# Block-diagonal feature weights as one load, small constants as one load, three plus eight more filler matmuls, new slots in every order table

### Which function is being tuned?

```python
def feature_map(x, w, b):                       # per head, 16 -> 32 features
    z = einsum('nshd,ed->nshe', x, w) + b
    return concatenate([exp(z), exp(-z)], -1)

# self attention; n = query, m = key
q, k, v = einsum of layernorm(x) with query_proj, key_proj, value_proj
attn = softmax(einsum('bnkh,bmhk->bnhm', q, k) / sqrt(16), axis=1)
x = x + einsum('bnhv,dhv->bnd', einsum('bnhm,bmhv->bnhv', attn, v), output_proj)
# cross attention on the context c
fv = fk = feature_map(c); fq = feature_map(layernorm(x))
x = x + softmax(fq fk^T / 16, -1) fv @ fc_w.T + fc_b
# feed-forward
y = layernorm(x); y_prev = y shifted by one token
r = sigmoid((mu_r*y + (1-mu_r)*y_prev) W_r.T)
k = (mu_k*y + (1-mu_k)*y_prev) W_k.T
x = x + r * (square(relu(k)) W_v.T)
```

### What was edited?

Four things are changed. The feature weights come from memory as one array with the zeros between the blocks in it, in one transfer: before, GpSimd cleared the tile and eight transfers of 2 KB wrote the blocks. The feature bias, its signs, the mixing factors and the signs of the first q and k come as one array of 10 columns, in one early transfer in the place of the early `signs` one: before, there were four. There are three more fillers of one matmul each at the start, and eight more (14 in place of 6) after the last self attention. All slots are new, of which the diff shows those of the start, of the second half of the first q and k, and some of the end.

```diff
 FIRST = [
-    ("warm", (0, 2), dict(pe=-521)),
-    ("warm", (1, 2), dict(pe=-455)),
-    ("warm", (2, 2), dict(pe=-2489)),
-    ("ln1", (0,), dict(dve=-2718, pool=-2445, do=-2442)),
-    ("ln1", (1,), dict(dve=-2447, pool=-2435, do=-2442)),
-    ("cut", ("first",), dict(act=-1290, dve=-1301)),
-    ("cut", ("qk",), dict(act=-2394, dve=-2442)),
-    ("t1", (0,), dict(dve=-2405, pe=-38, act=-2372)),
-    ("t1", (1,), dict(pe=-35, act=-2325, dve=-2390)),
-    ("first", (0,), dict(pe=-29, act=-55, dve=-49)),
-    ("first", (1,), dict(pe=-18, act=-33, dve=0)),
-    ("qk", (0, 0), dict(dve=-448, sp=-676, pe=-35, act=-447)),
-    ("qk", (0, 1), dict(pe=-35, act=-141, dve=-119, sp=-484)),
-    ("cut", ("v0",), dict(act=-61, dve=-7)),
-    ("cut", ("v1",), dict(act=22, pool=25)),
-    ("ld", (1,), dict(sp=-145)),
-    ("load", ("o",), dict(sp=-2085)),
-    ("ld", (2,), dict(sp=-136)),
-    ("load", ("x1",), dict(sp=-373)),
-    ("load", ("fc",), dict(sp=-452)),
-    ("load", ("rest",), dict(sp=142)),
-    ("load", ("feat",), dict(sp=-89)),
-    ("v", (0, 0), dict(pe=24, act=22)),
-    ("v", (0, 1), dict(pe=22, dve=24)),
-    ("v", (0, 2), dict(pe=-2, act=9)),
-    ("v", (0, 3), dict(pe=37, dve=30)),
+    ("warm", (0, 2), dict(pe=-2864)),
+    ("warm", (1, 2), dict(pe=-59)),
+    ("warm", (2, 2), dict(pe=-393)),
+    ("ln1", (0,), dict(dve=-2796, pool=-2776, do=-2729)),
+    ("ln1", (1,), dict(dve=-2730, pool=-2768, do=-2729)),
+    ("cut", ("first",), dict(act=-990, dve=-983)),
+    ("cut", ("qk",), dict(act=-2613, dve=-2650)),
+    ("t1", (0,), dict(dve=-2679, pe=-109, act=-2674)),
+    ("t1", (1,), dict(pe=-74, act=-1076, dve=-2625)),
+    ("first", (0,), dict(pe=-40, act=-67, dve=-40)),
+    ("first", (1,), dict(pe=-11, act=-25, dve=-24)),
+    ("qk", (0, 0), dict(dve=-629, sp=-628, pe=-52, act=-626)),
+    ("qk", (0, 1), dict(pe=-26, act=-142, dve=-303, sp=-302)),
+    ("cut", ("v0",), dict(act=-595, dve=-574)),
+    ("cut", ("v1",), dict(act=-242, pool=-37)),
+    ("ld", (1,), dict(sp=-301)),
+    ("load", ("o",), dict(sp=-2065)),
+    ("ld", (2,), dict(sp=-290)),
+    ("load", ("x1",), dict(sp=-679)),
+    ("load", ("fc",), dict(sp=-305)),
+    ("load", ("rest",), dict(sp=47)),
+    ("load", ("feat",), dict(sp=-634)),
+    ("v", (0, 0), dict(pe=25, act=26)),
+    ("v", (0, 1), dict(pe=17, dve=14)),
+    ("v", (0, 2), dict(pe=-11, act=-10)),
+    ("v", (0, 3), dict(pe=39, dve=39)),
 ]
 
 ONCE = [
-    ("cut", ("o",), dict(act=3, pool=33)),
-    ("cut", ("fc",), dict(act=244, pool=247)),
-    ("feat", (), dict(sp=90, dve=87, act=83)),
-    ("kf", (0,), dict(pe=97, act=102)),
-    ("kf", (1,), dict(pe=143, act=169)),
-    ("warm", (3, 1), dict(pe=3236)),
-    ("warm", (4, 1), dict(pe=4144)),
-    ("warm", (5, 1), dict(pe=1621)),
-    ("warm", (6, 1), dict(pe=2929)),
-    ("warm", (7, 1), dict(pe=2667)),
-    ("warm", (8, 1), dict(pe=4467)),
+    ("cut", ("o",), dict(act=6, pool=29)),
+    ("cut", ("fc",), dict(act=251, pool=251)),
+    ("feat", (), dict(sp=105, dve=78, act=79)),
+    ("kf", (0,), dict(pe=117, act=129)),
+    ("kf", (1,), dict(pe=154, act=157)),
+    ("warm", (3, 1), dict(pe=3871)),
+    ("warm", (4, 1), dict(pe=3099)),
+    ("warm", (5, 1), dict(pe=3101)),
+    ("warm", (6, 1), dict(pe=1890)),
+    ("warm", (7, 1), dict(pe=2436)),
+    ("warm", (8, 1), dict(pe=1403)),
+    ("warm", (9, 1), dict(pe=2699)),
+    ("warm", (10, 1), dict(pe=2079)),
+    ("warm", (11, 1), dict(pe=2305)),
+    ("warm", (12, 1), dict(pe=2071)),
+    ("warm", (13, 1), dict(pe=1583)),
+    ("warm", (14, 1), dict(pe=2859)),
+    ("warm", (15, 1), dict(pe=3342)),
+    ("warm", (16, 1), dict(pe=4490)),
+    ("warm", (-1, 1), dict(pe=-1193)),
+    ("warm", (-2, 1), dict(pe=-622)),
+    ("warm", (-3, 1), dict(pe=-777)),
 ]
 
-ATTENTION = dict(scores=12, weigh=43, max=(10, 11), exp=(15, 15, 17, 18), rsum=25, scale=12, ot_hi=38, ot_lo=43)
+ATTENTION = dict(scores=11, weigh=42, max=(11, 12), exp=(15, 15, 17, 17), rsum=27, scale=12, ot_hi=38, ot_lo=44)
 PLAN
...
-    ("qk", 0, (1, 0), dict(pe=-3, act=-4, dve=3, sp=19)),
-    ("ld", 0, (4,), dict(sp=86)),
-    ("qk", 0, (1, 1), dict(pe=25, act=45, dve=43, sp=63)),
-    ("ld", 0, (3,), dict(sp=65)),
+    ("qk", 0, (1, 0), dict(pe=2, act=0, dve=5, sp=-3)),
+    ("ld", 0, (4,), dict(sp=121)),
+    ("qk", 0, (1, 1), dict(pe=22, act=37, dve=46, sp=120)),
+    ("ld", 0, (3,), dict(sp=53)),
...
 LAST
...
-    ("xs", (0,), dict(pe=1693)),
-    ("xs", (1,), dict(pe=1724)),
-    ("z", (1,), dict(pe=1708)),
-    ("pt", (0, 0), dict(pe=2332, act=956)),
-    ("xs", (2,), dict(pe=2174)),
-    ("xs", (3,), dict(pe=2281)),
-    ("pt", (3, 1), dict(pe=2381, act=1465)),
-    ("pv", (1,), dict(pe=3252)),
-    ("fc", (1,), dict(pe=3277, dve=1545)),
-    ("fr", (0,), dict(pe=4337, act=4372)),
+    ("xs", (0,), dict(pe=1062)),
+    ("xs", (1,), dict(pe=2084)),
+    ("z", (1,), dict(pe=2091)),
+    ("pt", (0, 0), dict(pe=2310, act=923)),
+    ("xs", (2,), dict(pe=2246)),
+    ("xs", (3,), dict(pe=2310)),
+    ("pt", (3, 1), dict(pe=2643, act=1453)),
+    ("pv", (1,), dict(pe=3462)),
+    ("fc", (1,), dict(pe=3501, dve=1579)),
+    ("fr", (0,), dict(pe=4998, act=4995)),
...
@@ -362,7 +373,7 @@
     return [sum(uses[u][0] == MISC_BANKS + i for u in units) for i in range(S_BANKS)]
 
 
-def build(nc, x, ctx_t, wqk, wv, wo, fm_t, fm_b, wfc, fc_b, wffn, mu, ident, sign, signs, wfirst, out):
+def build(nc, x, ctx_t, wqk, wv, wo, fm, small, wfc, fc_b, wffn, ident, wfirst, out):
     order = orders()
     uses = bank_uses(order["pe"])
     used_before = banks_before_scores(order["pe"], uses)
@@ -384,12 +395,11 @@
         wffn_sb = sb("wffn_sb", [P, 3, DC, D])
         fm_sb = sb("fm_sb", [P, 2, 4, 2, KD])
         fm_hi, fm_lo = sb("fm_hi", [P, 2, P], F32R), sb("fm_lo", [P, 2, P], F32R)
-        fmb = sb("fmb", [P, 1])
         fcb = sb("fcb", [P, D])
-        mu_sb = sb("mu_sb", [P, 2, DC])
         id_sb = sb("id_sb", [P, P])
-        sign_sb = sb("sign_sb", [P, 1])
-        signs_sb = sb("signs_sb", [P, 2, 2])
+        small_sb = sb("small_sb", [P, 10])
+        fmb, sign_sb = small_sb[:, 0:1], small_sb[:, 1:2]
+        mu_sb, signs_sb = (small_sb[:, at:at + 4].rearrange("p (i j) -> p i j", i=2) for at in (2, 6))
         power = sb("power", [P, 2])
 
         xn = [sb("xn1", [P, 2, D]), sb("xn23", [P, 2, D])]
@@ -447,7 +457,7 @@
 
         x_in, x_half_in = [sem(f"x_in{b}") for b in range(B)], sem("x_half_in")
         wqk_in, wv_in, wo_in, wfc_in, id_in = (sem(f"{n}_in") for n in ("wqk", "wv", "wo", "wfc", "id"))
-        fm_zero, fm_in, ctx_in, post_in = sem("fm_zero"), sem("fm_in"), sem("ctx_in"), sem("post_in")
+        fm_in, ctx_in, post_in = sem("fm_in"), sem("ctx_in"), sem("post_in")
         stack_in = [[sem(f"{o}_stack_in{i}") for i in range(STACK)] for o in "qk"]
         stack_out = [[sem(f"{o}_parts_out{c}") for c in range(2)] for o in "qk"]
         res_out = [sem(f"res_out{i}") for i in range(2)]
@@ -458,7 +468,7 @@
         consts_set, zeros_set, fm_ready, fm_cut = sem("consts_set"), sem("zeros_set"), sem("fm_ready"), sem("fm_cut")
         cut_hi = {w: sem(f"{w}_hi_cut") for w in ("first", "qk", "v0", "v1", "fc", "o")}
         cut_lo = {w: sem(f"{w}_lo_cut") for w in ("first", "qk", "v0", "v1", "fc", "o")}
-        signs_in, first_in, first_hi = sem("signs_in"), sem("first_in"), sem("first_hi")
+        small_in, first_in, first_hi = sem("small_in"), sem("first_in"), sem("first_hi")
 
         var_ready = [sem("var_ready1"), sem("var_ready23")]
         rstd_ready = [sem("rstd_ready1"), sem("rstd_ready23")]
@@ -564,7 +574,7 @@
             sp.dma_start(id_sb[:], ident).then_inc(id_in, 16)
             sp.dma_start(first_raw, wfirst).then_inc(first_in, 16)
             sp.dma_start(wqk_raw, wqk).then_inc(wqk_in, 16)
-            sp.dma_start(signs_sb[:], signs).then_inc(signs_in, 16)
+            sp.dma_start(small_sb[:], small).then_inc(small_in, 16)
             sp.dma_start(wv_raw, wv).then_inc(wv_in, 16)
 
             def load(b, what):
@@ -577,20 +587,13 @@
                     sp.dma_start(wfc_raw[:], wfc).then_inc(wfc_in, 16)
                 elif what == "feat":
                     sp.dma_start(ctx_sb[:], ctx_t).then_inc(ctx_in, 16)
-                    sp.dma_start(sign_sb[:], sign).then_inc(fm_in, 16)
-                    sp.dma_start(fmb[:, :], bass.AP(fm_b.tensor, 0, [[0, 8], [1, KD], [1, 1]])).then_inc(fm_in, 16)
-
-                    sp.wait_ge(fm_zero, 1)
-                    for h in range(8):
-                        sp.dma_start(fm_sb[h * KD:(h + 1) * KD, h // 4, h % 4, :, :],
-                                     bass.AP(fm_t.tensor, 0, [[KD, KD], [0, 2], [1, KD]])).then_inc(fm_in, 16)
+                    sp.dma_start(fm_sb[:], fm).then_inc(fm_in, 16)
                 elif what == "x1":
                     sp.dma_start(x_sb[:, NT:2 * NT, :], xv[:, NT:2 * NT, :]).then_inc(x_in[1], 16)
                 else:
                     for n in range(2, X_RING):
```

(234 more changed lines are left out.)

105 lines of the change are left out of this document (25 added, 80 removed).

### Where does the old version spend its time?

How to read it: one execution, slowest core, us unless ns; L and a number is a source line. 1 busy time by engine, 2 the same in 40 slices (tenths; PEclk the granted TensorE clock), 3 DMA queues, 4 the chain that set the end, 5 groups by cost and what they waited for, 6 DMA issues and landing times.

```text
span 462.1 us, 8164 instructions
## 1 busy us (share of the span) xinstructions
PE 435.8 (94%) x2716; PEld 273.7 (59%) x2716; DVE 374.8 (81%) x689; ACT 299.3 (65%) x732; POOL 135.7 (29%) x181
## 2 busy tenths in 40 slices
...
GB/s 284 184 222 246 153 47 0 48 136 138 223 53 48 0 1 48 115 182 32 197 0 2 159 3 45 160 137 90 140 1 24 94 1 1 0 42 5 2 1 45
DMA packets 22561, 38.23 MB, mean 83 GB/s; under 512 B 2808, under 2 KB 7160, under 8 KB 22392
## 3 DMA queue, kind: packets, MB, share of 16 engines
...
## 4 chain that ended last, share of the span: by engine, by line
PE 78%; DVE 8%; ACT 4%; issue 3%; DMA 3%; SPq 2%; POOL 1%; ACTq 0%; DVEq 0%; POOLq 0%
PE av_bank L720 21%; PE m_bank L652 10%; PE s_pair L706 7%; PE m_bank L656 7%; PE m_bank L868 3%; PE m_bank L772 3%; PE m_bank L856 3%; ACT e_sb L959 3%; PE m_bank L793 2%; PE m_bank L928 2%; DVE nmax L1158 2%; PE m_bank L737 2%; PE m_bank L917 2%; PE m_bank L939 2%; PE m_bank L756 1%
## 5 line engine op out<-in xcount | busy, mean ns | idle before, releaser
L959 ACT ACTIVATE e_sb<-s_pair,nmax 128x512 f32<-128x512 f32 x256 | 173.4, 690 | 49.5 <-DVE nmax L1158 49.2
L1158 DVE TENSOR_REDUCE nmax<-s_pair 128x2 f32<-128x1024 f32 x128 | 152.6, 1212 | 12.7 <-PE s_pair L706 12.3
L720 PE MATMUL av_bank<-e_sb,v_sb 128*64 128x512 f32 x512 | 125.1, 609 | 3.1 <-POOL v_sb L1430 2.8
L1430 POOL TENSOR_TENSOR v_sb<-v_sb,rsum 128x256 f32<-128x256 f32 x64 | 39.7, 621 | 210.2 <-DVE rsum L1166 188.8
L720 PEld LDWEIGHTS av_bank<-e_sb,v_sb 128*64 128x64 f32 x512 | 31.4, 137 | 57.5 <-issue 49.3
L706 PE MATMUL s_pair<-q_st,k_st 64*128 64x512 f32 x256 | 49.7, 453 | 4.6 <-ACT e_sb L959 4.4
L959 ACT ACTIVATION_READ_ACCUMULATOR e_sb<-s_pair,nmax 128x1 f32 x256 | 52.9, 206 | 0.0
L706 PEld LDWEIGHTS s_pair<-q_st,k_st 64*128 64x128 f32 x256 | 20.8, 185 | 52.7 <-issue 27.6
L1457 POOL TENSOR_TENSOR sx<-sx,xrec 128x512 f32<-128x512 f32 x24 | 24.9, 1044 | 41.0 <-DVE xrec L1339 41.0
L652 PE MATMUL m_bank<-wo_hi,ot_hi 128*128 128x256 f32 x128 | 36.6, 292 | 0.0
L656 PE MATMUL m_bank<-wo_lo,ot_hi 128*128 128x256 f32 x128 | 35.0, 279 | 0.0
(11 more groups left out here) (176 smaller groups left out, 813.0 us busy)
## 6 DMA issues: line engine op xcount, KB each, us to landing
...
```

Source lines behind the costliest of these rows:

```text
L720: mm = pe.matmul(av_bank[n % AV_BANKS][64 * par:64 * par + 64, :], v_sb[:, m, 2 * p + par, :], e_sb[:, (4 * q + 2 * i + par) % E_RING, :], ...
L959: act.activation(e_sb[:, g % E_RING, :], s_pair[k // 2][:, k % 2, :], ACT.Exp, bias=nmax[:, g % 8:g % 8 + 1], accum_out=esum[:, q % 4, k:k ...
L1158: dve.tensor_reduce(nmax[:, at:at + 2], s_pair[i][:, :, :], AX_X, ALU.max, negate=True)\
L1430: pool.tensor_tensor(v_sb[:, m:m + 2, 2 * p:2 * p + 2, :], v_sb[:, m:m + 2, 2 * p:2 * p + 2, :], rsum[:, q % 4, :].rearrange("p (m h) -> p ...
```

### How long did it take before?

| what | value |
|---|---|
| median of 3 runs | 462.02 us (461.2 to 463.01) |
| the profiled execution's own time | 463.88 us |
| its span in the profile | 462.1 us |
| TensorE (PE) busy | 435.8 us, 94% |
| VectorE (DVE) busy | 374.8 us, 81% |
| ScalarE (ACT) busy | 299.3 us, 65% |
| GpSimd (POOL) busy | 135.7 us, 29% |
| mean granted TensorE clock | 0.972 |
| PE's share of the chain that ended last | 78% |

### What was expected?

TensorE was taken to set the pace from about 60 to 400 us, SyncE's queue to be on the chain at the start, the cross attention's softmax to idle TensorE at the end; 462.0 - 3 - 1.5 = 457.5 us, range 452.5 to 461.5.

### What happened to the run time?

Change in run time: -1.2%.

The kernel after takes 457.0 us (median of 6 runs, 456.45 to 458.72), the kernel before 463.03 us in 6 runs beside it (461.2 to 464.07). The ratio is 0.9881, 95% interval 0.9851 to 0.9911: 1.2% faster, some 5.5 us by the ratio (the medians lie 6.0 us apart).

A forecast was written before the change was run, and what follows sets the result against it.

The forecast's parts named there:

- 3 us from the start: Start, 24 to 60 us: of 8 us idle time and clock loss on TensorE, 3 us counted as gained.
- 1.5 us from the end: After the cross attention's softmax: fillers keeping the clock up could save some 3 us; less their cost, 1.5 us counted.
- nothing from the middle: About 60 to 400 us: TensorE sets the pace, no matmul is removed, slots move it by tenths of a per cent; 0.
- this step: SyncE's queue at the start: one issue of some 0.45 us replaces ten, freeing about 4.5 us ahead of second q.
- 8 us of idle time and lower clock: TensorE, 24 to 60 us: idle 1.88 and 2.73 us, plus 3.4 us lost at clock 0.86.
- The way to the other side: Start and end: delayed first scores cancel the queue's gain, four fillers cost 2.5 us; 464.5 us; chance of slower 0.13.

### Why was the prediction right, and where its terms were not?

The forecast was 457.5 us, faster: 3 us from the start, 1.5 us from the end, nothing from the middle. The measured time is 457.0 us. Direction and size were right. That the sum comes within 0.5 us is partly luck: beside the kernel after, the kernel before took 463.03 us and not 462.0, so 4.5 us were forecast and 5.5 to 6.0 gained, the start gave more than its term, and the fillers of the end gave nothing that the times show.

**The main cause is SyncE's queue at the start.** Before the change it spent 24.93 to 29.90 us on ten small transfers for the cross attention, which VectorE reads only at 47.2 us, ahead of the second q, for which ScalarE waited until 34.48 us. With ScalarE held, TensorE idled 1.94 us and then ran some 7 us at its lower clock. Moving only these loads (and the context's) to an earlier place in the queue, still as separate transfers, gave 458.66 us against 462.07; merging them in the old place gave 458.75; in both traces that wait is gone and the clock from 36 to 60 us is 1.00 instead of 0.86. Either remedy is worth 0.8 to 0.9%, and with both the second is worth nothing: the new order with the old transfers takes 456.2 us, no more than the change as a whole. The forecast had this step right, and also that TensorE could not gain all of the 4.5 us freed: 3.3 to 3.4 came out. How much it could gain, the forecast did not work out: its 3 us are a share, taken by eye, of 8 us of idle time and lower clock.

**The start was put too low, at 3 us in all: one loss was left out.** The forecast looked at 24 to 60 us only. From 12 to 24 us TensorE was always busy, 12.00 of 12 us, and nothing idle met the eye; but the granted clock was 0.82, and the first q and k ran at 0.43 us a matmul, where 0.23 was to be had. The three added fillers ahead of the first transposes and a pair moved behind them keep the clock at 1.00; the first scores start at 19.48 instead of 22.01 us, and these fillers alone take the kernel from 462.07 to 460.08 us (ratio 0.9968, interval 0.9944 to 0.9991). The merged transfers and these fillers together give 457.84 us against 463.39, 1.04% or 4.8 us by the ratio (interval 2.8 to 6.9), nearly the whole.

**The end was put at 1.5 us for fillers that keep the clock up, and they did not earn it.** The mechanism was seen rightly on both sides: in the profiled execution of the kernel after, the clock is 1.00 instead of 0.74 from 420 to 440 us, and the fillers cost time on the chain. The sizes were not. With the eight added fillers taken out again the clock from 420 to 430 us is 0.66 instead of 1.00, and the time is 456.79 us, the same: six fillers in a row, 2.86 us, make VectorE wait 1.17 us, and that takes back what the clock gives. Nor do they keep it up each time: with all new slots and fillers and the old transfers it was 0.80 there in the profiled execution. In the traces the end, from the last value matmul to VectorE's last instruction, takes 58.1 us before (401.40 to 459.47) and 58.2 us with the start alone changed (395.11 to 453.29); with the new order it takes 57.4 us without the added fillers (395.07 to 452.49) and 56.9 us with them (395.20 to 452.09; 57.2 in the other trace that has them). No trace with the old order has less than 57.9 us. So the new order may be worth some 0.8 us, an estimate from single executions; the times, 457.0 and 457.84 us, have ratios whose intervals overlap, and no run changed the order of the end alone. This stays open.

**The middle was put at 0, and the traces show 0.** With all the old slots there, and only the start changed, the self attention ends at 395.11 us, with all the new ones at 395.20.

**The way to the other side came in one half only, and small.** The loads ahead of the first q and k were to delay the first scores. They fall where the queue had nothing to do, from 4.8 to 13.7 us, and the first scores start 2.8 us earlier (19.20 against 22.01). Four of the added fillers were to fall on the final chain for 2.5 us: three of them do make VectorE's third maximum 1.5 us late, but with the clock that they keep up the time is the same as without.

On the clock, the Trainium skill ("TensorE: Matmul & The Clock Gate", Part 1) says that the low clock is the default and activity releases it, and it gives 426.7 and 215.7 ns for 512 columns. The traces show both levels: 0.43 us from one matmul to the next at the lower one, as stated, and 0.23 us at the higher one, a little more. On queues, the Trainium skill ("DMA: Bandwidth & Descriptors", Issuing engines are not separate DMA queues) says that the time to initiate a transfer is usually small beside the transfer itself. For a single transfer the trace agrees: the 2 KB load of the signs holds the queue of the kernel before for 0.43 us, and 5.1 us pass from its issue to its landing. But the issues add up one behind the other: eight transfers of 2 KB held the queue for 3.67 us, and with it the urgent transfer behind them.
